# A message-passing kernel: the last wait on another engine, the last sums in two halves, tile 0 by sides, fewer and wider loads

**Profile.** How to read it: one execution, slowest core, us unless ns; L and a number is a source line. 1 busy time by engine, 2 the same in 40 slices (tenths; PEclk the granted TensorE clock), 3 DMA queues, 4 the chain that set the end, 5 groups by cost and what they waited for, 6 DMA issues and landing times.

```text
span 749.3 us, 13064 instructions
## 1 busy us (share of the span) xinstructions
PE 720.2 (96%) x3508; PEld 590.7 (79%) x3508; DVE 592.4 (79%) x1994; ACT 470.8 (63%) x892; POOL 365.2 (49%) x305
## 2 busy tenths in 40 slices
PE   5699999999999999999999999999999999999992
PEld 4578888888888888888888888888888888888881
DVE  2688878878878888888888888888888788777861
ACT  2576576666666757657666666675765766666640
POOL 7433232222322323223157776767677777677622
PEclk9699999999999999999999999999999999999997
DMA  8999999999999999999967878787878787878735
GB/s 257 393 373 389 364 362 354 353 386 362 350 369 346 368 361 358 357 357 378 366 110 137 138 142 147 133 147 140 145 136 145 136 142 142 149 134 132 109 39 68
DMA packets 36401, 183.14 MB, mean 244 GB/s; under 512 B 7306, under 2 KB 7502, under 8 KB 33720
## 3 DMA queue, kind: packets, MB, share of 16 engines
q0 software_dynamic: 29792, 77.00, 49.7%
q1 hardware_dynamic: 6192, 105.65, 36.9%
q10 hardware_dynamic: 392, 0.20, 0.1%
HBM read 157.23 MB, written 128.88 MB: 382 GB/s over the span
## 4 chain that ended last, share of the span: by engine, by line
PE 96%; issue 2%; ACT 1%; POOL 1%; DVE 0%; ACTq 0%; POOLq 0%
PE z_ps L569 25%; PE z_ps L571 24%; PE z_ps L570 24%; PE ht_ps L553 11%; PE agg_ps L578 5%; PE agg_ps L579 5%; PE ht_ps L625 1%; POOL out L225 0%; ACT ht_hi L439 0%; ACT m_hi L467 0%; ACT xg L455 0%; DVE m_lo L347 0%; DVE zb L304 0%; DVE ht_lo L296 0%; ACT xg L446 0%
## 5 line engine op out<-in xcount | busy, mean ns | idle before, releaser
L569 PE MATMUL z_ps<-w_hi,ht_hi 128*128 128x512 f32 x784 | 319.2, 407 | 10.2 <-issue 9.2
L571 PE MATMUL z_ps<-w_hi,ht_lo 128*128 128x512 f32 x784 | 311.0, 397 | 0.0
L570 PE MATMUL z_ps<-w_lo,ht_hi 128*128 128x512 f32 x784 | 310.8, 396 | 0.0
L439 ACT CAST ht_hi<-ht_ps 128x512 fp32r<-128x512 f32 x196 | 105.6, 591 | 224.5 <-PE ht_ps L553 187.1
L208 POOL DMA_INDIRECT xg<-x,src_i x98 | 103.4, 1055 | 240.3 <-PE ht_ps L553 225.1
L225 POOL DMA_INDIRECT out<-ring,add_i x98 | 157.8, 1610 | 105.7 <-DMA out<-ring,add_i 52.1
L569 PEld LDWEIGHTS z_ps<-w_hi,ht_hi 128*128 128x128 f32 x784 | 148.0, 189 | 43.7 <-issue 10.9
L571 PEld LDWEIGHTS z_ps<-w_hi,ht_lo 128*128 128x128 f32 x784 | 147.6, 188 | 36.1
L570 PEld LDWEIGHTS z_ps<-w_lo,ht_hi 128*128 128x128 f32 x784 | 148.3, 189 | 31.5
L296 DVE TENSOR_TENSOR ht_lo<-ht_ps,ht_hi 128x512 fp32r<-128x512 f32 x196 | 126.1, 684 | 12.9 <-issue 12.3
L455 ACT ACTIVATE xg<-xg,rstd 128x512 f32<-128x512 f32 x196 | 131.4, 724 | 2.7 <-DVE rstd L290 2.6
(11 more groups left out here) (41 smaller groups left out, 426.4 us busy)
## 6 DMA issues: line engine op xcount, KB each, us to landing
out<-x SPq DMA_DIRECT2D x125, 800.0 KB, 8.2
ring<-w_t SPq DMA_DIRECT2D x4, 512.0 KB
xg<-x,src_i POOLq DMA_INDIRECT x98
xg<-x,dst_i POOLq DMA_INDIRECT x98
out<-ring,add_i POOLq DMA_INDIRECT x98
row_lanes<-src_rows ACTq DMA_DIRECT2D x49, 4.0 KB
out<-x SPq DMA_DIRECT2D x1, 768.0 KB
bias_bc<-bias SPq DMA_DIRECT2D x1, 256.0 KB
```

The source lines that it names most:

```text
L439: nc.scalar.copy(ht_hi[:, b, s, :], ht_ps[b][s][:, :]).then_inc(hi_ready, 1)
L569: nc.tensor.matmul(z_ps[b][:, :], hi, w_hi[:, c, :], start=(c == 0), stop=False)
L570: nc.tensor.matmul(z_ps[b][:, :], hi, w_lo[:, c, :], start=False, stop=False)
L571: last = nc.tensor.matmul(z_ps[b][:, :], lo, w_hi[:, c, :], start=False, stop=(c == K - 1))
```

**Old kernel.**

- median of 3 runs: 754.32 us (753.96 to 754.37)
- profiled execution: 750.99 us
- its span, first to last instruction: 749.3 us
- TensorE: busy 720.2 us (96%), 3508 matmuls
- VectorE, ScalarE, GpSimd: busy 592.4, 470.8, 365.2 us
- data moved: 183.14 MB

**Computes.**

```
h = max(layernorm(x), 0)                      # per row, eps 1e-5
m = relu(concat(h[src], h[dst]) @ W.T + b)    # W: 512 x 1024
out = x + segment_sum(m, src, 50000)
```

**Change tried.**

- The two loads of node numbers become one of twice the width (`node_cols`, `node_i`). The host lays `W` out so that a partition's part of a load is 4,096 contiguous bytes and not two runs of 2,048.
- The copy into the spare rows (L177) and its wait are gone.
- GpSimd's last wait, for all adds to have landed, becomes SyncE's last instruction.
- Tile 0: a semaphore for each side's gather. VectorE and ScalarE take the steps for side 0, then for side 1, each in instructions of its own; the high and low parts of weight pieces 2 and 3 come between those of the two sides.
- Tile 97: TensorE runs the products of side 0, then the two sums of tile 96's own matrix, then the products of side 1, then the other four sums, those with the high part ahead of those with the low one. ScalarE copies tile 95's sum ahead of tile 96's relu. VectorE copies the last sum, and the last add waits for that (`last_filled`).

The diff, cut to its core:

```diff
@@ SyncE
-            sp.dma_start(dst_i[:, :], dst_cols).then_inc(dst_loaded, 16)
-            sp.dma_start(src_i[:, :], src_cols).then_inc(src_loaded, 16)
-            w_chunks = w_t.rearrange("(k p) o -> p k o", p=P)
+            sp.dma_start(node_i[:, :], node_cols).then_inc(nodes_loaded, 16)
+            w_of = w_chunks.rearrange("p (k o) -> p k o", o=OUT)
             for n in range(W_LOADS):
                 if n == 2:
-                    sp.wait_ge(x_arrived[0], 16 * SIDES)
+                    for side in range(SIDES):
+                        sp.wait_ge(first_arrived[side], 16)
...
-            sp.dma_start(out[N:N + 3 * P, :], x[0:3 * P, :]).then_inc(spare_filled, 16)
...
+            sp.wait_ge(scattered, 16 * TILES)
@@ GpSimd
-                    pool.wait_ge(spare_filled, 16)
...
-                    pool.wait_ge(ring_filled, t + 1)
+                    if t == TILES - 1:
+                        pool.wait_ge(last_filled, 1)
+                    else:
+                        pool.wait_ge(ring_filled, t + 1)
...
-            pool.wait_ge(scattered, 16 * TILES)
@@ VectorE
+            def first_moments(s, mean_sem):
+
+                dve.wait_ge(first_arrived[s], 16)
+                nc.vector.bn_stats(stats[:, 0, s, :], xg[:, 0, s, :]).then_inc(stats_done, 1)
+                dve.wait_ge(stats_done, s + 1)
+                nc.vector.bn_aggr(mean_var[:, 0, s, :], stats[:, 0, s, :]).then_inc(var_ready, 1)
+                dve.wait_ge(var_ready, s + 1)
+                nc.vector.tensor_scalar(neg_mean[:, 0, s:s + 1], mean_var[:, 0, s, 0:1], -1.0, None, ALU.mult
+                                        ).then_inc(mean_sem, 1)
+
+            def first_scale(s, std_sem, rstd_sem):
...
+            def first_low_part(s):
...
             w_low_parts(0, W_FIRST)
-            statistics(0, 0)
-            aggregate(0, 0)
-            scales(0, 0)
-            low_parts(0, 0)
+            first_moments(0, first_mean)
+            first_scale(0, first_std, first_rstd)
+            first_moments(1, mean_ready)
+            first_scale(1, std_ready, rstd_done)
+            first_low_part(0)
             w_low_parts(W_FIRST, KD)
+            first_low_part(1)
             statistics(1, 1)
...
+            dve.wait_ge(agg_done, TILES)
+            nc.vector.tensor_copy(ring[:, (TILES - 1) % RING, :], agg_ps[1][:, :]).then_inc(last_filled, 1)
@@ ScalarE
-            deviation(0, 0)
-            centre(0, 0)
-            divide(0, 0)
-            high_parts(0, 0)
+            first_centre(0, first_mean, first_std)
+            first_divide(0, first_rstd)
+            first_centre(1, mean_ready, std_ready)
+            first_high_part(0)
+            first_divide(1, rstd_done)
             w_high_parts(W_FIRST, KD)
+            first_high_part(1)
             w_high_parts(KD, K)
@@ TensorE
-            for s in range(3 + XS * rounds, TILES + 1):
+            for s in range(3 + XS * rounds, TILES - 1):
...
+            def second_half_of_last_pair(t):
+
+                pe.wait_ge(same_ready, t + 2)
+                pe.wait_ge(mhi_ready, t + 2)
+                nc.tensor.matmul(agg_ps[0][:, :], same[:, 1, :], m_hi[:, 1, :], start=False, stop=False)
+                nc.tensor.matmul(agg_ps[1][:, :], same[:, 2, :], m_hi[:, 1, :], start=True, stop=False)
+                pe.wait_ge(mlo_ready, t + 2)
+                nc.tensor.matmul(agg_ps[0][:, :], same[:, 1, :], m_lo[:, 1, :], start=False, stop=True
+                                 ).then_inc(agg_done, 1)
+                nc.tensor.matmul(agg_ps[1][:, :], same[:, 2, :], m_lo[:, 1, :], start=False, stop=True
+                                 ).then_inc(agg_done, 1)
...
+            last_sum_of_triple(TILES - 5)
+            products(TILES - 1, 1, (0,))
+            first_half_of_last_pair(TILES - 2)
+            products(TILES - 1, 1, (1,))
+            second_half_of_last_pair(TILES - 2)
```

More of the change, by code:

```diff
@@ L23, in gnn_message_passing_kernel @@
     N, D = x.shape
-    TILES = src_cols.shape[1]
-    OUT = w_t.shape[1]
+    TILES = node_cols.shape[1] // 2
+    OUT = bias.shape[1]
     SIDES = 2
@@ L118, in gnn_message_passing_kernel @@
         x_arrived = [sem(f"x_arrived{b}") for b in range(XS)]
+        first_arrived = [sem(f"first_arrived{s}") for s in range(SIDES)]
+        first_mean = sem("first_mean")
+        first_std = sem("first_std")
+        first_rstd = sem("first_rstd")
         lanes_made = sem("lanes_made")
@@ L260, in statistics @@
                 b = m % 2
-                dve.wait_ge(x_arrived[m], 4 * (t - m) + 32)
+                dve.wait_ge(x_arrived[m], 4 * (t - m) + (0 if m == 0 else 32))
                 for s in range(SIDES):
@@ new lines, in first_scale @@
+            def first_scale(s, std_sem, rstd_sem):
+                near = rough[:, 0, s:s + 1]
+                dve.wait_ge(std_sem, 1)
+                nc.vector.reciprocal(near, std[:, 0, s:s + 1]).then_inc(rstd_sem, 1)
+                dve.wait_ge(rstd_sem, 1)
+                nc.vector.scalar_tensor_tensor(out=newton[:, 0, 0, s:s + 1], in0=mean_var[:, 0, s, 1:2], scalar=EPS,
+                                               in1=near, op0=ALU.add, op1=ALU.mult).then_inc(rstd_sem, 1)
+                dve.wait_ge(rstd_sem, 2)
+                nc.vector.tensor_tensor(newton[:, 0, 1, s:s + 1], newton[:, 0, 0, s:s + 1], near, ALU.mult
+                                        ).then_inc(rstd_sem, 1)
+                dve.wait_ge(rstd_sem, 3)
+                nc.vector.tensor_scalar(newton[:, 0, 2, s:s + 1], newton[:, 0, 1, s:s + 1], -0.5, 1.5, ALU.mult,
+                                        ALU.add).then_inc(rstd_sem, 1)
+                dve.wait_ge(rstd_sem, 4)
+                nc.vector.tensor_tensor(rstd[:, 0, s:s + 1], newton[:, 0, 2, s:s + 1], near, ALU.mult
+                                        ).then_inc(rstd_sem, 1)
@@ L500, in step @@
                     centre(s + 2, (m + 2) % XS)
-                if triple:
+                if triple and s < TILES - 1:
                     store_sum(s - 2, 0, True)
@@ L518, in _, with first_centre, first_divide, first_high_part @@
             w_high_parts(0, W_FIRST)
-            deviation(0, 0)
-            centre(0, 0)
-            divide(0, 0)
-            high_parts(0, 0)
+            def first_centre(s, mean_sem, std_sem):
+                act.wait_ge(var_ready, s + 1)
+                nc.scalar.activation(std[:, 0, s:s + 1], mean_var[:, 0, s, 1:2], ACT.Sqrt, bias=eps[:, :]
+                                     ).then_inc(std_sem, 1)
+                act.wait_ge(mean_sem, 1)
+                nc.scalar.activation(xg[:, 0, s, :], xg[:, 0, s, :], ACT.Relu, bias=neg_mean[:, 0, s:s + 1]
+                                     ).then_inc(centred, 1)
+            def first_divide(s, rstd_sem):
+                act.wait_ge(rstd_sem, 5)
+                act.wait_ge(centred, s + 1)
+                nc.scalar.activation(xg[:, 0, s, :], xg[:, 0, s, :], ACT.Copy, scale=rstd[:, 0, s:s + 1]
+                                     ).then_inc(h_ready, 1)
+            def first_high_part(s):
+                act.wait_ge(transposed, s + 1)
+                nc.scalar.copy(ht_hi[:, 0, s, :], ht_ps[0][s][:, :]).then_inc(hi_ready, 1)
+            first_centre(0, first_mean, first_std)
[3 more added lines that the diff above has]
+            first_divide(1, rstd_done)
             w_high_parts(W_FIRST, KD)
+            first_high_part(1)
             w_high_parts(KD, K)
@@ L539, in _ @@
                     step(s + d, (RING + 3 + d) % XS, again=True)
-            for s in range(RING + 3 + XS * rounds, TILES + 2):
+            for s in range(RING + 3 + XS * rounds, TILES + 1):
                 step(s, s % XS, again=True)
+            act.wait_ge(scattered, 16 * (TILES - RING))
+            store_sum(TILES - 2, 0, True)
         @block.tensor
```

51 lines of the change are left out of this document (30 added, 21 removed).

**Effect.** New time over old: 0.9858, so faster.

The changed kernel took 743.91 us (median of 4 runs, 743.67 to 744.09), the kernel before beside it 754.35: ratio 0.9858 [0.9844, 0.9872], 10.4 us less. Forecast were 750.0, 4.3 us less. The sign held, and so did the wide range of 740.0 to 753.6 us, but by luck: it was drawn to take in the times of rivals B and C, not a shorter long stage. The forecast's own range, 747.9 to 751.2, did not hold, and three of the sum's four terms were off.

A forecast was written before the change was run, and what follows sets the result against it. TensorE was taken to bound the kernel, full from 42.2 to 733.6 us, so only start and end could gain: 3.1 + 0.22 + 0.95 = 4.3 us, from 754.32 to 750.0 us. Own range 747.9 to 751.2, wide range 740.0 to 753.6.

The forecast's parts named there:

- Rival B: Start: the 8 us stall before tile 0's casts goes altogether; 10.9 us gained plus 3.3 at the end, 740.1 us; 15%.
- Rival C: End: GpSimd's DRAIN waits for the adds, so moving the wait gains nothing; 0.22 + 0.95 remain, 753.1 us; 17%.
- long stage: From 42.2 to 733.6 us, TensorE busy 691.39 of 691.40 us at full clock; said to keep its length.
- last wait to SyncE: End: GpSimd's DRAIN runs beside the data's landing, SyncE pays 0.21 us instead of 3.33; gain 3.1 us, bounds 0 to 3.3.
- last sums split: End: two of the last pair's six sums move ahead of tile 97's second half; gain 0.22 us, bounds −0.48 to +0.7.
- tile 0 side by side: Start: less VectorE work left ahead of tile 1's statistics; gain 0.95 us through to tile 1's transposes, taken as stall-independent.
- the sign against: End: TensorE's DRAIN, 1.67 us across the last sums, suggested a DRAIN covers its engine's work in hand, against the 3.1 us.
- Rival D: Start: two stalls in a row, side 1's divide queued behind side 0's cast; 6.7 us lost against 3.3 won, 757.7 us; 7%.
- the second stall: Start: side 1's transposes of tile 0 go unseen 10.2 us after side 0's stall; slower overall from 6.8 us.
- the first gather at 3.5: Start: one load of node numbers lets the first gather start at 3.5 us instead of 4.05, 0.55 us earlier.
- weights' packets: Weight loads in packets of 4,096 bytes: taken as 0; bounds ±0.3 us for a rate a tenth better or worse.
- spare rows: Dropping this copy takes 0.79 MB, 2.1 us, off SyncE's queue; 0 under the long stage, else 2.1 us at most.

The follow-up runs named there:

- half the copies: Changed kernel with 65 of the 125 copies left out and adds allowed 16 tiles earlier: 743.23 us; with tile 0 taken together as before: 742.47 us.
- gathers spread: Changed kernel with half its copies left out, adds allowed 16 tiles earlier, and early gathers spread out instead of one unbroken stream: 729.66 us, ratio 0.9679.

**Why the prediction was wrong.**

The step that failed is in its first paragraph: "only three copies and two matmuls near the end touch this stage, so it keeps its length". I costed the node numbers' edit by its load alone. That it moves 32 bytes of addresses under the whole stage was not weighed, and it is 8.7 of the 10.4 us.

The terms, one by one:

| term | forecast | measured |
|---|---|---|
| long stage | 0 | −8.7 to −9.3 (two runs that move addresses) |
| last wait to SyncE | −3.1 | −1.4 to −1.8 (wait put back; 1.6 in the traces) |
| last sums split | −0.22 | about −0.3 (traces: last issue ends 7.57 us behind the last product's end, was 8.33, less the 0.46 that the product is later) |
| tile 0 side by side | −0.95 | +0.8 (half the copies, both orders) |

Together −9.6 to −10.6, against −10.4. The run that takes the 32 bytes back weighs the last three together on one chip: 752.57 against 754.55, 2.0 us less. The terms give 0.9 to 1.3 of that; the rest is not assigned. The forecast's own range was added up wrongly, too: 754.32 − 3.1 − 3 − 0.7 is 747.5, not 747.9.

*The DRAIN.* It lay between the forecast and rival C: it does begin early, and it does wait for something of the adds. I took 3.33 us to be its own length and named TensorE's DRAIN, which spans its work, as the sign against; that sign was right. By the Trainium skill (Perfetto Trace Analysis, section "Sequencer-only Instruction (DRAIN, etc)") the record of such an instruction holds execution without the semaphore wait. The trace agrees, but 3.33 became 8.76 us: execution itself holds what is under way. Rival C had the mechanism, for the DRAIN's end hangs on the landing; its price was too high, since behind the landing 1.91 us are left and not 3.49.

*The start.* The gain of 0.95 was worked out "without a stall", and then booked though a stall was there. With one, whatever hangs behind it counts, not what is ready ahead of it, and the new order leaves more behind: side 1's divide and transposes. Rival D saw that queue, but not that one release ends both waits; the second stall didn't come (side 1's cast followed its transposes at 28.70 by 1.15 us). Rival B's price, 10.9 us, was near (13.6 with gathers spread), its condition wasn't met, and the time would not have come: the chain of adds, not TensorE, is next. I had read GpSimd's 336.98 us of 691 as slack; in its second half its queue is a chain of waits for landings that busy time doesn't show.

*Right:* the first gather at 3.5, the first copy 2.8 us behind the last product (2.77), weights' packets and spare rows without effect that could be seen, sums split hidden where said.

Not settled: why the increment comes late in a stream of gathers. Nor is it the increment alone: in 11 of the 14 traces with the stream whole and 60 warming transposes some or all of tile 0's transposes are themselves 0.5 to 1.6 us apart, where 0.11 is their step when the stream is broken up. On the chip of the half copies, the changed kernel:

```profile
13.89 0.27 PE L622 MATMUL ht_ps<-identity,xg 128*128 128x128 f32 x1 [1.16 <-issue]
14.62 0.27 PE L622 MATMUL ht_ps<-identity,xg 128*128 128x128 f32 x1 [0.46 <-issue]
15.33 0.27 PE L622 MATMUL ht_ps<-identity,xg 128*128 128x128 f32 x1 [0.43 <-issue]
16.75 0.37 PE L622 MATMUL ht_ps<-identity,xg 128*128 128x128 f32 x1 [1.15 <-issue]
```

The loading of code is not what shows: the two instruction queues of that trace move no packet from 0 to 40 us. Breaking up the stream removes the stall (cast at 12.7 to 13.3 us in four kernels), but in the earlier trace rows casts came at 21.56 and 24.39 with gathers going on to 27.9. That execution was 3.3 us faster than the median of its kernel; that the others had the cast near 27 us, as in all kernels with the old order that were traced since, is likely and not shown.

**What to carry to other kernels.**

Before costing an edit of declarations, list what it does to the addresses of everything behind it, and compare the step from start to start of the bounding engine's instructions, not its busy share. When a stall ends at a release that an edit doesn't touch, count only the work behind the release. And ask of each chain of waits, busy or not, how much slack it has: here the next bound lay some 10 us behind the first in the kernel before and hardly any in the changed one. A wait's length is not that slack where one cause hides another.

**What the runs showed of the hardware.**

A 128x512 product whose weights (ht) start at 32 modulo 64 bytes in SBUF follows the last after 231 to 235 ns, 233.2 in the mean; at 64 modulo 128 after 226 to 232, 229.1 to 229.3 in the mean; at a multiple of 128 mostly after 227, 228.2 in the mean. In time the last step gave 2.0 us, the first 8.7 to 9.3.

GpSimd's DRAIN took 3.33 us with nothing under way, to the nanosecond in three kernels. With two adds under way it ended 1.91 us behind the release by their landing in 12 traces of 17, where the other order takes 3.49.

TensorE's increments were seen 4 to 14 us behind the modelled end of their transposes, while GpSimd issued gathers every 1.31 us, and 2.1 to 2.8 us after the stream stopped (not in the trace of the kernel before, where they came during the stream).
